# Cross attention and a mixture of experts: scores of the first batch as products of halves, and a new order of the first tiles

**Profiler page.** One profiled execution on the slowest core, in us unless ns is written; L12 is line 12 of the kernel. 1 busy time (PEld: TensorE's weight loads), 2 busy tenths in 40 slices (PEclk: granted clock), 3 DMA queues, 4 the chain that ended last, 5 costly groups with the idle time before them and its releaser, 6 DMA issues. The chain is left out here.

```text
span 148.9 us, 2430 instructions
## 1 busy us (share of the span) xinstructions
PE 141.4 (95%) x807; PEld 120.2 (81%) x807; DVE 95.2 (64%) x216; ACT 89.6 (60%) x183; POOL 84.2 (57%) x77
## 2 busy tenths in 40 slices
PE   7997899999999999999999989999999999999992
PEld 7964577999899989998978858887778888889981
DVE  2146769467887685833875686799683846263753
ACT  3348486888578845888333857663556455664440
POOL 2674066037909570965593575359776466556750
PEclk9999999999999999999999999999999999999999
DMA  3888930004000500040000272000001502000002
GB/s 77 292 285 255 380 91 0 0 0 132 17 0 0 131 14 0 0 141 4 0 0 2 37 317 70 4 2 0 0 2 37 246 0 75 0 0 0 0 0 70
DMA packets 7509, 10.00 MB, mean 67 GB/s; under 512 B 1189, under 2 KB 5066, under 8 KB 7242
## 3 DMA queue, kind: packets, MB, share of 16 engines
q1 hardware_dynamic: 7354, 9.86, 20.7%
q10 hardware_dynamic: 144, 0.00, 0.1%
HBM read 9.31 MB, written 0.54 MB: 66 GB/s over the span
## 5 line engine op out<-in xcount | busy, mean ns | idle before, releaser
L456 POOL TENSOR_TENSOR probsT_lo<-probs,probsT_hi 128x512 fp32r<-128x512 f32 x20 | 25.8, 1290 | 15.4 <-ACT probsT_hi L620 14.5
L1009 PE MATMUL scores<-xn2T_hi,w_hi 128*128 128x512 f32 (+1 forms) x72 | 27.5, 382 | 0.0
L1010 PE MATMUL scores<-xn2T_lo,w_hi 128*128 128x512 f32 (+1 forms) x72 | 26.6, 370 | 0.0
L1011 PE MATMUL scores<-xn2T_hi,w_lo 128*128 128x512 f32 (+1 forms) x72 | 26.6, 370 | 0.0
L910 DVE TENSOR_TENSOR probs<-scores,probs 128x512 f32<-128x512 f32 x20 | 13.8, 690 | 14.6 <-PE scores L1011 7.8
L620 ACT ACTIVATE probsT_hi<-probs 128x512 fp32r<-128x512 f32 x20 | 12.7, 635 | 15.9 <-DVE probs L910 15.7
L456 POOL TENSOR_TENSOR probsT_lo<-ctx_sb,probsT_hi 128x512 fp32r<-128x512 f32 x10 | 13.1, 1310 | 11.8 <-ACT probsT_hi L620 11.8
L614 ACT ACTIVATE probs<-scores 128x512 f32<-128x512 f32 x31 | 18.2, 589 | 2.1 <-PE scores L1011 2.1
L694 DVE TENSOR_REDUCE row_max<-scores 128x1 f32<-128x1024 f32 (+1 forms) x16 | 15.7, 988 | 2.6 <-PE scores L1081 1.1
L372 POOL TENSOR_TENSOR rstd<-var_eps,neg_half 128x2 f32<-128x2 f32 x8 | 6.2, 772 | 18.4 <-DVE var_eps L672 18.4
L519 ACT ACTIVATE probs<-scores,neg_max 128x1024 f32<-128x1024 f32 (+1 forms) x16 | 14.8, 930 | 2.2 <-DVE neg_max L698 2.2
(11 more groups left out here) (181 smaller groups left out, 343.7 us busy)
## 6 DMA issues: line engine op xcount, KB each, us to landing
w_raw<-in_L_ffn_w_dram SPq DMA_DIRECT2D x12, 256.0 KB, 2.8
ctx_sb<-gates_scratch SPq DMA_DIRECT2D x2, 1024.0 KB, 4.8
ctx_sb<-in_ctx_dram SPq DMA_DIRECT2D x6, 256.0 KB, 3.3
ctx_sb<-in_ctx_dram SPq DMA_DIRECT2D x3, 512.0 KB, 6.0
out_dram<-x_sb SPq DMA_DIRECT2D x4, 128.0 KB, 1.9
x_sb<-in_x_dram SPq DMA_DIRECT2D x1, 384.0 KB, 5.4
ctx_sb<-in_ctx_dram SPq DMA_DIRECT2D x4, 32.5 KB
x_sb<-in_x_dram SPq DMA_DIRECT2D x1, 128.0 KB, 2.1
```

The costliest lines, as they stand in the source:

```text
L456: nc.gpsimd.tensor_tensor(h_lo[:, n % 3, :], h_f[n % 3], h_hi[:, n % 3, :].bitcast(F32), ALU.subtract).then_inc(hl_done, 1)
L1009: nc.tensor.matmul(dst, lhs_hi, rhs_hi, start=first, stop=False)
L1010: nc.tensor.matmul(dst, lhs_hi, rhs_lo, start=False, stop=False)
L1011: return nc.tensor.matmul(dst, lhs_lo, rhs_hi, start=False, stop=last)
```

**Timings so far.**

| what | before |
|---|---|
| median of 3 runs | 150.26 us (150.22 to 150.71) |
| the profiled execution | 150.71 us, its span 148.9 us |
| TensorE busy | 141.4 us (95%), 807 matmuls |
| VectorE busy | 95.2 us (64%) |
| ScalarE busy | 89.6 us (60%) |
| GpSimd busy | 84.2 us (57%) |
| waits of TensorE, the sum of the waits view | 4.4 us |

**Reference program.**

```python
# x: 4 x 256 x 128, ctx: 4 x 1601 x 128, all fp32; E = 4 experts, F = 512
kp = ctx @ Wk.T;  vp = ctx @ Wv.T + bv;  qp = layernorm(x) @ Wq.T + bq
scores = qp @ kp.T / sqrt(128)                 # per batch: 256 x 1601
x = x + (softmax(scores) @ vp) @ Wo.T + bo
t = layernorm(x)
probs = softmax(t @ router_w + router_b)       # 4 experts, the top 2 are kept
gates = the top 2 probs, scaled to a sum of 1
h = silu(t @ w1[e]) * (t @ w3[e])              # for each expert e
out = x + sum_e gates[:, e] * (h @ w2[e])
```

**Change tried.** Batch 0's scores become three products of halves like the others': ScalarE writes high halves, VectorE low halves, and VectorE makes both halves of two groups of keys (batch 0's last, batch 1's second) and the copy of `woT`. x of batch 1 is loaded by itself, and x of batches 2 and 3 after the context of batch 1. The transposes of batch 1's x come before those of its context, ScalarE's copy of them before the first exps; the first tile's maximum and exp are taken in three pieces. The router's two halves stand side by side in one operand, so a batch's logits need four matmuls and not six, and VectorE adds the two parts. Among the experts some small work moves by one or two units, and GpSimd makes the last low half.

```diff
-        slots += [("ctxT", 1, 0), ("ctxT", 1, 1), ("woT",), ("xn1T", 1), ("q", 1), ("vo_w",), ("ctxT", 1, 2), ("ctxT", 1, 3),
+        slots += [("xn1T", 1), ctx_slot(1, 0), ctx_slot(1, 1), ("q", 1), ("woT",), ("vo_w",), ctx_slot(1, 2), ctx_slot(1, 3),
...
-        late = {2: [("logits", 2), ("attn", 3)], 3: [("gates", 0)], 6: [("xn2T", 3)], 8: [("logits", 3)],
+        late = {2: [("logits", 2), ("attn", 3)], 3: [("gates", 0)], 7: [("xn2T", 3)], 9: [("logits", 3)],
...
             load_ctx(0)
-            sp.dma_start(xs[:, 1:B], xv[:, 1:B]).then_inc(x_loaded, 16)
+            sp.dma_start(xs[:, 1], xv[:, 1]).then_inc(x1_loaded, 16)
             load_ctx(1)
+            sp.dma_start(wo_sb[:, :], wo).then_inc(wo_loaded, 16)
+            sp.dma_start(xs[:, 2:B], xv[:, 2:B]).then_inc(x_loaded, 16)
             sp.dma_start(wv_sb[:, :], wv).then_inc(wvo_loaded, 16)
-            sp.dma_start(wo_sb[:, :], wo).then_inc(wvo_loaded, 16)
...
 # GpSimd
             context_high(0)
+            ln1(1)
             context_low(0)
-            ln1(1)
             ln1(2)
...
 # GpSimd, at the end
+            n, c = UNITS - 1, BATCH_COLUMNS[BPH - 1]
+            pool.wait_ge(hh_done, UNITS + BPH - 1)
+            pool.wait_ge(y_done, n - 2)
+            nc.gpsimd.tensor_tensor(h_lo[:, n % 3, c], h_f[n % 3][:, c], h_hi[:, n % 3, c].bitcast(F32),
+                                    ALU.subtract).then_inc(hl_done, 1)
...
 # ScalarE
+            def first_exp(i, done):
+                act.wait_ge(max_ready, 1)
+                c = slice(i * BANK, (i + 1) * BANK)
+                nc.scalar.activation(probs[:, 0, c], score_columns(i * BANK, (i + 1) * BANK), ACT.Exp, bias=neg_max[:, 0:1],
+                                     accum_out=exp_sum[:, 0, 2 * i:2 * i + 1]).then_inc(done, 1)
...
-            for g in range(1, NG):
-                take_ctxT(0, g)
-
+            take_ctxT(0, 1)
+            take_ctxT(0, 2)
+
+            take_xn1T(1)
+            first_exp(0, first_exped)
+            first_exp(1, exped)
+            take_q(1)
             take_ctxT(1, 0)
-            exp_half(0, 0)
-            take_ctxT(1, 1)
             exp_half(0, 1)
-            take_weights(("woT",), woT)
-            take_xn1T(1)
-            take_q(1)
             take_weights(("vo_w",), vo_w)
...
 # VectorE
+            def first_maxima():
+                dve.wait_ge(first_scored, 1)
+                nc.vector.tensor_reduce(row_max[:, 0, 0:1], score_columns(0, BANK), AXX, ALU.max).then_inc(dve_step, 1)
+                dve.wait_ge(scored, 1)
+                nc.vector.tensor_reduce(row_max[:, 0, 1:2], score_columns(BANK, SPLIT_A), AXX, ALU.max).then_inc(dve_step, 1)
+                dve.wait_ge(scored, 2)
+                nc.vector.tensor_reduce(row_max[:, 0, 2:3], score_columns(SPLIT_A, KC), AXX, ALU.max).then_inc(dve_step, 1)
+                steps[0] += 3
+                dve.wait_ge(dve_step, steps[0])
+                nc.vector.tensor_reduce(neg_max[:, 0:1], row_max[:, 0, :], AXX, ALU.max, negate=True).then_inc(max_ready, 1)
...
+            def ctxT_both(b, g):
+                s = ctx_slot(b, g)
+                dve.wait_ge(filled, place[s] + 1)
+                lo, hi = 4 * g * P, min(4 * (g + 1) * P, KC)
+                then(nc.vector.tensor_copy(ctxT_hi[:, b % 2, lo:hi], bank(s)[:, 0:hi - lo]))
+                nc.vector.tensor_tensor(ctxT_lo[:, b % 2, lo:hi], bank(s)[:, 0:hi - lo],
+                                        ctxT_hi[:, b % 2, lo:hi].bitcast(F32), ALU.subtract).then_inc(dve_took, 1)
...
             ln1_stats(0)
             ln1(0)
+            ctxT_low(0, 0)
+            q_low(0)
+            ctxT_low(0, 1)
+            ctxT_low(0, 2)
+            ctxT_both(0, 3)
             ln1_stats(1)
-            maxima(0)
+            first_maxima()
+            take_woT()
+            ctxT_both(1, 1)
+            q_low(1)
             ctxT_low(1, 0)
-            ctxT_low(1, 1)
             maxima(1)
-            q_low(1)
             ln1_stats(2)
...
 # VectorE, among the experts: xn2T_low(3) at unit 8 (was 7), combine(0) 9 (8), logits of batch 3 at 11 (9)
...
 # TensorE
+                if t == 1 and h == 0:
+                    pe.wait_ge(first_exped, 1)
+                elif t >= 1:
                     pe.wait_ge(exped, 2 * t - 1 + h)
...
-                if b == 0:
-                    for c0, c1 in pieces:
-                        if j == 0:
-                            pe.wait_ge(act_took, takes(ctx_slot(b, (min(c1, KC) - 1) // BANK), "A"))
-                        ins = nc.tensor.matmul(score_columns(c0, c1), q_whole[:, q], whole_columns(c0, c1),
-                                               start=True, stop=True)
-                    ins.then_inc(scored, 1)
-                    return
-
                 for c0, c1 in pieces:
+                    if t == 1 and c0 == BANK:
+                        pe.wait_ge(exped, 1)
...
                 for j in range(NJ):
                     q = slice(b * S + j * P, b * S + (j + 1) * P)
-                    ins = matmul3(bank(s)[:, j * E:(j + 1) * E], xn2T_hi[:, q], xn2T_lo[:, q], rw_hi[:, :], rw_lo[:, :])
+                    dst = bank(s)[:, 2 * E * j:2 * E * (j + 1)]
+                    nc.tensor.matmul(dst, xn2T_hi[:, q], rw_pair[:, :], start=True, stop=False)
+                    ins = nc.tensor.matmul(dst, xn2T_lo[:, q], rw_high[:, :], start=False, stop=True)
...
             score(0, 0)
             score(0, 1)
+            fill_xn1T(1)
             fill_ctxT(1, 0)
             fill_ctxT(1, 1)
+            fill_q(1)
             fill_woT()
-            fill_xn1T(1)
             score(1, 0)
-            fill_q(1)
+            pe.wait_ge(dve_took, takes(("woT",), "D"))
+            pe.wait_ge(wvo_loaded, 48)
+            fill_product(("vo_w",), (wv_sb[:, :], woT[:, :]))
             score(1, 1)
-            pe.wait_ge(act_took, takes(("woT",), "A"))
-            fill_product(("vo_w",), (wv_sb[:, :], woT[:, :]))
```

More of the change, by code:

```diff
@@ L112, in xattn_moe_program @@
         rw_sb = sb("rw_sb", [P, E])
-        rw_hi = sb("rw_hi", [P, E], F32R)
-        rw_lo = sb("rw_lo", [P, E], F32R)
+        rw_pair = sb("rw_pair", [P, 2 * E], F32R)
+        rw_high = sb("rw_high", [P, 2 * E], F32R)
         rb_sb = sb("rb_sb", [P, E])
-        row_max = sb("row_max", [P, NT, 2])
+        row_max = sb("row_max", [P, NT, 3])
         neg_max = sb("neg_max", [P, NT])
-        exp_sum = sb("exp_sum", [P, NT, 2])
+        exp_sum = sb("exp_sum", [P, NT, 3])
         denom = sb("denom", [P, NT])
@@ L158, in xattn_moe_program @@
         y_sb = x_sb
[L159 to L165, removed]
         scores = ps("scores", 2048)
@@ L172, in xattn_moe_program @@
         b_ps = [scores[:, 1024:1024 + HT], scores[:, 1536:1536 + HT]]
-        x0_loaded, x_loaded = sem("x0_loaded"), sem("x_loaded")
+        x0_loaded, x1_loaded, x_loaded = sem("x0_loaded"), sem("x1_loaded"), sem("x_loaded")
         bq_loaded = sem("bq_loaded")
-        wqk_loaded, wvo_loaded, small_loaded = sem("wqk_loaded"), sem("wvo_loaded"), sem("small_loaded")
+        wqk_loaded, wo_loaded, wvo_loaded, small_loaded = sem("wqk_loaded"), sem("wo_loaded"), sem("wvo_loaded"), sem("small_loaded")
         ctx_start = sem("ctx_start")
@@ L184, in xattn_moe_program @@
         consts_ready = sem("consts_ready")
-        pad_ready = sem("pad_ready")
         pool_step = sem("pool_step")
@@ L192, in xattn_moe_program @@
         max_ready = sem("max_ready")
+        first_scored, first_exped = sem("first_scored"), sem("first_exped")
         exped = sem("exped")
@@ L208, in xattn_moe_program @@
         dve_step = sem("dve_step")
-        READERS = {"qk_w": "A", "q_bias": "A", "woT": "A", "vo_w": "A", "out_bias": "A", "xn1T": "A", "q": "Q", "ctxT_whole": "A", "ctxT": "AD",
+        READERS = {"qk_w": "A", "q_bias": "A", "woT": "D", "vo_w": "A", "out_bias": "A", "xn1T": "A", "q": "Q", "ctxT_dve": "D", "ctxT": "AD",
                    "probsT": "A", "probsT_split": "AD", "attn": "D", "xn2T": "AD", "logits": "D", "gates": "A",
@@ L222, in ctx_slot @@
         def ctx_slot(b, g):
-            return ("ctxT" if b else "ctxT_whole", b, g)
+            return ("ctxT_dve" if (b, g) in ((0, 3), (1, 1)) else "ctxT", b, g)
         def probs_slot(t, g):
@@ L417, in bias_x @@
                 pool.wait_ge(x0_loaded, 16)
+                pool.wait_ge(x1_loaded, 16)
                 pool.wait_ge(x_loaded, 16)
-                pool.wait_ge(scored, 2 * NJ)
                 nc.gpsimd.tensor_tensor(x_bias[:, :, :], x_sb[:, :, :],
@@ L494, in take_q @@
                 take(s)
-                nc.scalar.activation(q_hi[:, b % 2, :] if b else q_whole, bank(s)[:, 0:S], ACT.Identity,
+                nc.scalar.activation(q_hi[:, b % 2, :], bank(s)[:, 0:S], ACT.Identity,
                                      bias=q_bias[:, 0:1]).then_inc(q_rounded, 1)
@@ L501, in take_ctxT @@
                 lo, hi = 4 * g * P, min(4 * (g + 1) * P, KC)
```

(84 more changed lines are left out.)

**After the run.** Change in run time: +1.0%.

The changed kernel takes 152.19 us (median of 4 runs, 151.46 to 153.28) against 150.49 us for the kernel before, measured beside it: a ratio of 1.0102, interval 1.0067 to 1.0137, so it is about 1% slower.

What follows compares the result with a forecast made beforehand. The prediction took TensorE, busy 95% of the span, to bound the kernel. Its terms, +1.6 - 0.9 - 0.7, summed to 0.0; set slightly below the old 150.26, the forecast was 150.1 us, range 149.0 to 151.4.

Steps and rivals of the forecast that it cites:

- the later parts: After the start: four batches' logits need 4 issues instead of 6 each, minus 0.9 us; last x2 transposes one unit later, minus 0.7.
- the forecast's sum had +1.6: Start of the kernel: the matmul that began at 19.37 us starts near 21.0, entering the sum as +1.6 us.
- x's transposes slip to about 13.65 us: Start, TensorE: transposes of batch 1's x move from 13.07 to about 13.65 us, now ahead of the key transposes.
- the statistics at 10.0 us: Start, VectorE: batch 1's statistics come after batch 0's low halves, at about 10.0 us in place of 9.41.
- x loaded alone brings nothing: Start: x landing sooner buys nothing, as VectorE is not free to take its statistics.
- TensorE idle from about 11 us: Start: with x's transposes ahead of the key transposes, TensorE has nothing to do from about 11 us.
- The exps begin near 14.5: Start, ScalarE: it copies x's transposes first, so the first exps begin near 14.5 in place of 12.40 us.
- The second tile's last maximum comes about 1.6 us later: Start: with copies of q and keys between the exps, the second tile's last maximum comes about 1.6 us later.
- batch 1's scores start near 21.0: Start, TensorE: the matmul at 19.37 us, the third tile's scores, starts near 21.0.
- The forecast's own way to the other side: Second tile's maxima, behind another subtraction and two-step copy on VectorE, slip 2.5 us, not 1.6; end 151.1; slower chance 0.36.
- Batch 0's scores as three products of halves: Start, TensorE: three half products replace a slower full one, but the time saved is inside waits.

**Why the prediction was wrong.**

The forecast was 150.1 us, no change worth the name, within 149.0 to 151.4; the kernel takes 152.19.

The main cause of the outcome: in the changed order all of the start hangs on batch 1's normalised x, and its statistics run on VectorE behind the low halves of batch 0 (10.36 us, though x had landed at about 8: in a kernel without those halves the load released them at 7.82). TensorE stood 2.5 us for its transposes, ran at half clock afterwards, and ScalarE held the first exps, whose maximum was ready at 13.37 us, until 14.74. With only the statistics moved ahead of those halves the kernel took 149.56 us, 2.6 less; with only the halves of batch 0 undone, 149.31, 2.9 less. With all of the front undone and the later parts kept it took 148.69: the front costs 3.5 us where the forecast's sum had +1.6, and the later parts gain 1.75 against the 150.44 of the kernel before.

**The later parts (forecast: 0.9 us from the logits, 0.7 from the last transposes, together 1.6).** Right in total: alone they gave 1.75 us. The split was not tested by runs of its own. In the trace a batch's logits are four products 0.11 us apart in place of six, which is 0.22 for each of four batches; the last transposes of x2 no longer wait. By the traces TensorE was 0.67 us ahead after three batches' logits, as forecast, and 2.08 ahead by the transpose of the second half's gates, about 0.5 more than 0.22 and 0.70 add to it.

**x's transposes slip to about 13.65 us.** The mechanism was right, the size a little short: 14.02. The forecast put the statistics at 10.0 us and they came at 10.36. That x loaded alone brings nothing because VectorE is busy was right for this order, and it is just what made the loss: where VectorE was free, the statistics ran at 7.82 us.

**TensorE idle from about 11 us.** Foreseen (it was 11.5 to 14.0), but given no price. The forecast had no term for the clock. The granted clock fell to 0.50 a microsecond after the idle stretch and stayed there for about 3.5 us. With twelve unused matmuls in that stretch the clock stayed at 1.00 and the time was 151.4, so the term is 0.8 us by the medians and 0.6 by the two traces. The Trainium skill, "TensorE: Matmul & The Clock Gate", section "What's actually happening", says that a gate passes half of the clock's pulses, 1.2 GHz, after idleness, and that its activity monitor sets no level between this and the full 2.4 GHz. The 0.50 of this trace agrees.

**The exps begin near 14.5.** Right: 14.74.

**The second tile's last maximum comes about 1.6 us later, and batch 1's scores start near 21.0.** This is the step that failed. They came 3.38 us later (maximum at 21.26 against 17.88, scores at 22.75 against 19.37); even at full clock 2.78 later (20.66 and 22.15). The forecast named only ScalarE's copies and exps for it, and gave VectorE's chain no time in the sum. But VectorE stood from 13.37 to 16.48 us for the transpose of Wo, which on TensorE stands behind x's transposes, two groups of key transposes and q; only then could it do its 2.6 us of woT, both halves of a key group, q's low half and another low half. And the product `vo_w`, now ahead of the second tile's last scores, waits for the bank that the last of these frees. The forecast's own way to the other side, this chain on VectorE slipping by 2.5 us with the end at 151.1 us, was the right chain at 2.78 us, but still without the clock.

**Batch 0's scores as three products of halves.** The forecast said that what they save on TensorE lies inside waits. The runs bear it out: with full products and the new order the time was 149.31, with products of halves and early statistics 149.56, so the halves gain nothing even where they hurt least.

**Left open.** Even with the statistics early, batch 1's scores start 0.87 us later than with the front undone; with the halves undone and the new order kept they start 0.50 us later. The traces show TensorE waiting 0.5 and 0.9 us for VectorE's low half ahead of `vo_w`. Putting the second tile's maxima ahead of that low half only moved the wait (2.03 us) and gave 151.07 us, at clocks from 0.977 to 0.999, so which part of the order costs these 0.5 to 0.9 us stays open. Freeing `vo_w` from that bank wasn't tried, nor was letting ScalarE take the first exps ahead of its copy of x's transposes. How much of the 3.5 us the late exps cost by themselves is therefore not shown either.

**What to carry to other kernels.**

When an operand is moved to the head of a queue, time the whole path that makes it, and see where its first step stands on its own engine: here five small instructions behind the wrong neighbours cost 2.6 us. Add up a forecast by the engine that must wait for the moved thing and by every engine that waits for what stands behind it, and follow the banks: a product ahead of the critical scores waits for whoever reads its bank. And give a long idle stretch of TensorE a price of its own, since the matmuls behind it may run at half the clock: here that was 0.8 us behind 2.5 us of idleness.

**What the runs showed of the hardware.**

- The clock's fall came late. TensorE had no work from 11.5 to 14.0 us, worked again from 14.02 at full clock, and only after 15 us was granted 0.50, for about 3.5 us of solid work. In another kernel, with the second tile's maxima moved first and a wait of 2.7 us at the same place, the clock was already 0.59 in the microsecond from 13 us on, inside the wait, and 0.50 until 20; a further wait of 2.35 us, up to 23.3 us, was followed by 0.50 until 26.6.
- One program, several clocks. The kernel with early statistics and maxima first, with waits of 2.0 and 1.2 us, showed mean granted clocks of 0.977 to 0.999 over ten runs, and its time went with them in the main, 149.45 to 152.26 us. The kernels whose longest wait at the start was 1.4 us showed 0.994 to 1.000. The kernel before, whose longest was 1.0 us, showed 0.997 to 1.000 in twelve of its last 13 runs; one run, of 153.73 us, showed 0.988.
- What is late at batch 1's first scores arrives at the output unchanged: in five kernels with the later parts (the front undone, the halves undone, the statistics early, the idle stretch filled, and the whole change) these scores began at 19.32, 19.82, 20.19, 22.15 and 22.75 us, and the first output transposes at 117.44, 117.83, 118.26, 120.23 and 120.79: the differences agree within 0.11 us over 98 us of TensorE work.
